# Norms on GpSimd by adding a negated mean, and one score product moved forward on TensorE

**Profiler page.** One profiled execution on the slowest core, in us unless ns is written; L12 is line 12 of the kernel. 1 busy time (PEld: TensorE's weight loads), 2 busy tenths in 40 slices (PEclk: granted clock), 3 DMA queues, 4 the chain that ended last, 5 costly groups with the idle time before them and its releaser, 6 DMA issues.

```text
span 1085.4 us, 26018 instructions
## 1 busy us (share of the span) xinstructions
PE 950.0 (88%) x8388; PEld 650.3 (60%) x8388; DVE 990.3 (91%) x3198; ACT 741.1 (68%) x1659; POOL 747.5 (69%) x1136
## 2 busy tenths in 40 slices
PE   5678799999999999999999999999999999888884
PEld 3345565666666666666666666666666666555642
DVE  4999999999999999999999999999999999995443
ACT  2657577686868767686867767686776768675651
POOL 3836665776868777777877777686877777676430
PEclk8778899999999999999999999999999999999996
DMA  7330100001010100101010000101010010000000
GB/s 236 97 96 18 33 18 19 20 15 40 16 40 16 36 9 14 38 15 40 15 37 19 23 20 15 40 15 41 15 36 15 8 37 15 23 14 23 2 8 8
DMA packets 25983, 33.84 MB, mean 31 GB/s; under 512 B 3538, under 2 KB 23290, under 8 KB 25850
## 3 DMA queue, kind: packets, MB, share of 16 engines
q1 hardware_dynamic: 25146, 31.91, 9.6%
q10 hardware_dynamic: 704, 0.27, 0.1%
HBM read 22.98 MB, written 1.64 MB: 23 GB/s over the span
## 4 chain that ended last, share of the span: by engine, by line
DVE 60%; PE 17%; issue 13%; POOL 5%; ACT 3%; DMA 1%; DVEq 0%; ACTq 0%; POOLq 0%; another core or an unknown queue 0%; SPq 0%
DVE R L1307 24%; DVE V L1286 23%; PE PA L501 6%; DVE nb L1190 5%; PE S L501 3%; PE PB L501 2%; PE TB L552 2%; POOL XN L1358 2%; POOL WT L1389 1%; DVE stats L1085 1%; PE C L501 1%; POOL rstd L1354 1%; DVE CX L1097 1%; PE S0a L501 1%; ACT ER L892 1%
## 5 line engine op out<-in xcount | busy, mean ns | idle before, releaser
L1307 DVE MATCH_REPLACE8 R<-V,R 128x361 f32<-128x361 f32 (+1 forms) x624 | 317.9, 514 | 0.0
L1286 DVE MAX8 V<-R 128x8 f32<-128x361 f32 (+1 forms) x624 | 299.6, 516 | 3.0
L1389 POOL TENSOR_TENSOR WT<-E,ER 128x361 f32<-128x361 f32 (+1 forms) x208 | 198.8, 961 | 79.4 <-ACT ER L892 77.5
L861 ACT ACTIVATE PT<-TB 128x384 f32<-128x384 f32 (+1 forms) x403 | 193.2, 479 | 73.6 <-PE TB L552 72.4
L501 PE MATMUL S<-K,QB 128*128 128x361 f32 (+1 forms) x420 | 161.7, 472 | 0.0
L552 PE MATMUL TB<-ident_sb,WT 128*128 128x128 f32 (+1 forms) x624 | 106.4, 281 | 22.7 <-POOL WT L1389 19.8
L1190 DVE TENSOR_REDUCE nb<-S 128x1 f32<-128x361 f32 (+1 forms) x195 | 100.4, 515 | 28.3 <-PE S L501 28.2
L892 ACT ACTIVATE ER<-R,nb 128x361 f32<-128x361 f32 (+1 forms) x208 | 123.0, 595 | 3.9 <-DVE R L1307 3.9
L1052 ACT ACTIVATE E<-S,nb 128x361 f32<-128x361 f32 (+1 forms) x195 | 109.9, 564 | 21.9 <-DVE nb L1190 20.7
L552 PE MATMUL TB<-ident_sb,E 128*128 128x128 f32 (+1 forms) x585 | 98.4, 277 | 26.2 <-ACT E L1052 15.9
L552 PEld LDWEIGHTS TB<-ident_sb,WT 128*128 128x128 f32 (+1 forms) x624 | 73.7, 146 | 54.8 <-issue 27.1
(11 more groups left out here) (177 smaller groups left out, 2161.2 us busy)
## 6 DMA issues: line engine op xcount, KB each, us to landing
ctxT<-in_ctxT SPq DMA_DIRECT2D x32, 361.0 KB, 3.1
KS<-KP SPq DMA_DIRECT2D x32, 180.5 KB, 2.2
PT<-in_w_up SPq DMA_DIRECT2D x4, 704.0 KB, 6.0
PT<-in_w_down SPq DMA_DIRECT2D x8, 256.0 KB, 4.0
Xin<-in_x SPq DMA_DIRECT2D x16, 100.0 KB
QR<-QR SPq DMA_DIRECT2D x32, 50.0 KB, 1.8
out<-X SPq DMA_DIRECT2D x16, 100.0 KB
PT<-in_w_down SPq DMA_DIRECT2D x8, 96.0 KB, 4.2
```

Source lines behind the costliest of these rows:

```text
L861: last = nc.scalar.activation(dst, src, func if bias is None else ACT.Identity, **({} if bias is None else {"bias": bias}))
L1286: ins = nc.vector.max(out=V8[0:n, q, r, :], in_=src)
L1307: ins = nc.vector.match_replace(out=r_of(t)[0:n, :], in_to_replace=V8[0:n, q, r, :], in_values=src, imm_value=GONE)
L1389: nc.gpsimd.tensor_tensor(WT[q][0:n, 0:KEYS], E[ebuf(b, t)][0:n, :], ER[q][0:n, :], ALU.subtract).then_inc(w0_ready, 1)
```

**Timings so far.**

| what | value |
|---|---|
| time, median of 3 runs | 1090.4 us (1090.01 to 1092.2) |
| profiled execution | 1087.23 us, its span 1085.4 us |
| DVE busy | 990.3 us, 91% of the span |
| PE busy | 950.0 us, 88% |
| POOL busy | 747.5 us, 69% |
| ACT busy | 741.1 us, 68% |
| chain of waits, by engine | DVE 60%, PE 17%, issue 13%, POOL 5%, ACT 3% |
| DVE waiting for PE's scores `S` before `nb` | 28.2 us in 36 waits |
| `tensor_scalar` of one column on POOL (`nb`) | 205 ns |

**Reference program.**

```python
x = x + topk_attention(layernorm(x), ctx)   # 16 heads, 361 keys, the 32 largest scores of a row kept
x = x + moe(layernorm(x))                   # 8 experts, 2 per token, and a shared one
x = x + rope_attention(layernorm(x), ctx)   # 16 heads, 361 keys, plain softmax
x = x + fp6_linear(layernorm(x))            # blocks of 32 rounded to an fp6 grid

def layernorm(x, eps=1e-5):
    return (x - mean(x)) / sqrt(var(x) + eps)
```

**Patch.** POOL's norm gets one more instruction, which negates the mean between the add and the power; the last instruction then adds the negated mean instead of subtracting the mean. On PE, at ticks in `SOONER`, the second attention's scores are issued ahead of that tick's `weighted1` and transposes instead of after them. Ticks run from 0 to 27, so of the two entries only 26 occurs; there it concerns tile 11 of the batches that aren't `alone`.

```diff
--- before.py
+++ after.py
@@ -165,6 +165,7 @@
         ctxT1 = sb("ctxT1", [P, KC, KEYS])
         stats = sb("stats", [TOK, 4, 6])
         mv = sb("mv", [TOK, 4, 2])
+        minus_mean = sb("minus_mean", [TOK, 4])
         rstd = sb("rstd", [TOK, 4])
         XN = [sb(f"XN{n}", [TOK, DM]) for n in range(4)]
         XNT = [sb(f"XNT{n}", [P, KC, TOK]) for n in range(4)]
@@ -281,6 +282,8 @@
 
         def pt1_of(st, k):
             return second(st, k, 2)
+
+        SOONER = (26, 28)
 
         def alone(b):
 
@@ -829,7 +832,7 @@
                     if mid and FIRST_UP < k < FIRST_UP + len(UPS) - 1:
                         expert_up(st, k - FIRST_UP + 1)
                     b1 = st.batch(s1_of(st, k)[1]) if s1_of(st, k) else None
-                    if b1 and alone(b1):
+                    if b1 and (alone(b1) or k in SOONER):
                         scores1(st, b1, s1_of(st, k)[0])
                     if k % 2 == 0:
                         weighted1(st, k)
@@ -845,7 +848,7 @@
                         weighted1(st, k)
                     if k == LAST_AT:
                         weighted0(st, k)
-                    if b1 and not alone(b1):
+                    if b1 and not alone(b1) and k not in SOONER:
                         scores1(st, b1, s1_of(st, k)[0])
 
             pe.wait_ge(zeroed, N_ZEROED)
@@ -1350,12 +1353,13 @@
                 gp.wait_ge(mv_ready[n], b.n(1, 1))
                 settle()
                 m = link(nc.gpsimd.tensor_scalar(rstd[:, n:n + 1], mv[:, n, 1:2], 1e-5, None, ALU.add))
+                link(nc.gpsimd.tensor_scalar(minus_mean[:, n:n + 1], mv[:, n, 0:1], -1.0, 1.0, ALU.mult, ALU.mult))
                 linked(m)
                 m = link(nc.gpsimd.tensor_tensor(rstd[:, n:n + 1], rstd[:, n:n + 1], minus_half[0:TOK, :], ALU.pow))
                 linked(m)
                 if free:
                     wait(gp, free[0], free[1])
-                nc.gpsimd.tensor_scalar(XN[n][:, :], x, mv[:, n, 0:1], rstd[:, n:n + 1], ALU.subtract, ALU.mult).then_inc(xn_ready[n], 1)
+                nc.gpsimd.tensor_scalar(XN[n][:, :], x, minus_mean[:, n:n + 1], rstd[:, n:n + 1], ALU.add, ALU.mult).then_inc(xn_ready[n], 1)
 
             def by_head(QB, h, q, ready):
```

**Forecast.** DVE, busy 91% of the span, was taken to bound the kernel. PE's 0.22 us at each of 14 seams gave 3.1 us, plus half a microsecond elsewhere: 1090.4 - 3.6 = 1086.8 us, range 1083.0 to 1092.8.

**After the run.** Run time stayed within half a per cent, down by 0.35%.

| what | before | after |
|---|---|---|
| time, median of 11 runs each | 1091.26 us (1089.28 to 1092.72) | 1086.87 us (1084.91 to 1089.97) |
| ratio, after to before | | 0.9965, 95% interval 0.9955 to 0.9975 |
| profiled execution | 1087.23 us, span 1085.4 us | 1087.35 us, span 1085.5 us |

The change takes 0.35% off, some 3.8 us by the ratio. It is on the long side in its turn: that execution took 1092.62 us, where the median is 1091.26, so the two traces lie 5.3 us apart.

A forecast was written before the change was run, and what follows sets the result against it.

The forecast's parts named there:

- That add-and-multiply is quick on POOL: POOL's norm: add-and-multiply about 0.45 us, chance three in four, against 1235 ns; negation some 0.2 us; norm ends about 0.55 us earlier.
- That PE can use 0.22 us of it per seam: Seam between two steps, tick 26: score products hold PE, so its remaining work starts about 0.22 us earlier; 14 seams, 3.1 us.
- That the reordering gives nothing: Tile 11's scores ahead of three transposes: DVE's 0.46 us wait there goes, but tile 12's wait takes that time back.
- Half a microsecond for the first norm and the last steps: Outside the seams, the first norm and the last steps may add half a microsecond of gain.
- The way to the other side: Add-and-multiply on POOL as slow as subtract-and-multiply: the extra instruction adds 0.2 us at each of 14 seams, giving 1093.2 us.

**Why the prediction was right in its number, and where a step of it failed.**

The main cause is the norm's last instruction on POOL: adding the negated mean takes 550 ns where subtracting the mean took 1235. With the same program subtracting a copy of the mean, the kernel took 1093.19 us (ratio 1.0015 to the kernel before), against 1086.87 us with the addition (0.9965). Putting the scores of tile 11 in front alone made it slower (1093.66 us, 1.0017), and the quicker norm without the reordering was at least as fast as the whole change (1085.53 us, 0.9945). The prediction was 1086.8 us, 3.6 us less than the time before; the measured gain is 3.8 us by the ratio. The number is right, but that is in part luck: the sum behind it is not the one that was measured. That sum was made at the seam between two steps, where PE waits for the norm at tick 24, makes the second attention's scores of tiles 11 and 12 with other work between, and DVE waits for both.

- **That add-and-multiply is quick on POOL** (expected 0.45 us and 0.2 us for the negation): this step held, as a guess with a chance of three in four: it takes 550 and 190 ns. From the start of the add to the end of the norm it was 2.25 us at one seam before (551.45 to 553.70) and 1.69 us after (552.59 to 554.28), 0.56 us less; expected was 0.55. The Trainium skill, in the page "GPSIMD Engine Reference", section "Engine selection", calls one-input elementwise work on this engine roughly line-rate; here one shape takes 407, 550 or 1235 ns by its pair of operations, so the measurement decides.
- **That PE can use 0.22 us of it per seam**: this step failed. PE starts the norm's transposes 0.40 us after the last score pass, not 0.30, so the quicker norm without the reordering shortens the seam period by 0.12 us (61.98 to 61.86), and the whole change by 0.10 us (to 61.88). Over 14 seams that is 1.4 us instead of 3.1. The 0.30 us had been read where a 64-row tile follows the same pass; where operands with 100 or 128 rows follow and nothing else holds PE, the traces mostly show 0.39 to 0.43 us, in the kernel before too. The Trainium skill, in the page "TensorEngine Tiling (Array Packing)", section "Key Properties", says that changing the tiling mode drains TensorE; the score passes here use 64 rows of the array at a time, and the trace's 0.1 us more agrees with it, though no run changed that alone.
- **That the reordering gives nothing**: DVE's wait at tile 11 did go, and tile 12 took it back (0.46 to 0.79 us), as predicted. But it isn't free. PE's part of the seam grows by some 0.02 us, and the kernel is 0.17% slower with the reordering alone, more than the seams explain. The quicker norm without the reordering also kept its full clock in the step between the last two row maxima of tile 12, which took it 25.11 us, where with the whole change PE fell to half clock from about 1041 to 1044 us and the step took 26.30 us; whether that comes of the order or of chance stays open.
- **Half a microsecond for the first norm and the last steps**: also mis-sized, and this is what made the sum come out. At full clock the changed kernel gains 0.5 us in the step from 933 us on (61.66 to 61.14) and 0.2 us in the next; with 1.1 us in the eleven steps before, the traces show 1.8 us in all. Most of the rest goes with PE's granted clock, which the prediction didn't have. In a second trace of the kernel before, PE fell to 1.2 GHz from 951 to 958.5 us (granted 0.54), after six microseconds with 1.85 us of idle gaps, and that step took 63.64 us instead of 61.66: 1.98 us. The changed kernel's trace keeps 2.4 GHz there. From the row maximum near 1037 us to the end it is 1.2 us shorter than that second trace, but 0.35 us longer than the trace of the page before, whose clock held from there to about 1066 us; so these 1.2 us can't be put down to the quicker norm. With the addition only in the norm at tick 8 (ahead of the experts), which is what PE waits for just ahead of 951 us, no seam was shorter and the kernel still gained 2.5 us (0.9977, interval 0.9965 to 0.9989); with it only in the norm at tick 24 the seams gave their 0.12 us each and the kernel gained 2.8 us (0.9974).
- **The way to the other side** (a slow addition, 0.2 us more per seam, 1093.2 us): not what happened, but the kernel that subtracts a copy of the mean has just such a slow last instruction, and its seam is 0.17 us longer. Its 1093.19 us agree with the 1093.2 by chance: measured side by side it is some 1.6 us above the kernel before, not 2.8.

What stays open is when the clock falls, and with it where part of the gain comes from. The same waits of PE near 951 us stood in traces with the fall and without it, and the kernel that subtracts a copy, whose norm is the slowest, had no fall in its one trace. That a quicker norm makes the fall rarer is argued from the time of the kernel with the addition at tick 8 alone, and from the mean granted clock of single executions: 0.963 or less in 26 of 29 executions of the kernel before in one comparison, in 10 of 18 in another and in 6 of 12 in a third, and in 2 of 11 of the changed one. Against it stands the kernel that subtracts a copy, with 2 of 11 as well and the longer times. Nor does the clock make up the whole gain: the 17 of these executions of the kernel before at 0.965 or more took 1090.0 us in the median, the 42 at 0.963 or less 1092.3, and the changed kernel 1086.87. None of this is shown execution by execution, since only a few have a trace, and the mean also holds the falls of the load stage, in the first 130 us.

**What to carry to other kernels.**

On POOL, price an elementwise instruction by its pair of operations and not by its shape alone: writing x - m as x + (-m) took more than half off one of them here, for 190 ns of extra work on a column. When a producer gets faster, look at what its consumer still does at that moment, and take the consumer's gap from rows with the same shapes. Moving a product forward on an engine that is busy through the whole stretch only moved the wait to the next consumer here.

**What the runs showed of the hardware.**

- On POOL `tensor_scalar` over 100x256 in float32 takes 407 ns with multiply and multiply (immediates), 550 ns with add and multiply (columns), and 1235 ns with subtract and multiply (columns).
- PE's clock fell to 1.2 GHz for about 7 us (951 to 958.5 us) late in the kernel, after six microseconds in which PE was busy 4.15 us, with 0.94 us as its longest gap up to the fall, at the cost of 1.98 us of the step's time. In another execution of the same program, with the same 4.15 us, it did not fall.
- After the start of a 64-row score pass, products with 64-row operands start 0.30 us later, and those with 100 or 128 rows mostly 0.39 to 0.43 us later, where nothing else holds PE.
